# Attention's output projection: fp32 products instead of three f16 products each

**Profiler page.** One profiled execution on the slowest core, in us unless ns is written; L12 is line 12 of the kernel. 1 busy time (PEld: TensorE's weight loads), 2 busy tenths in 40 slices (PEclk: granted clock), 3 DMA queues, 4 the chain that ended last, 5 costly groups with the idle time before them and its releaser, 6 DMA issues.

```text
span 999.7 us, 32798 instructions
## 1 busy us (share of the span) xinstructions
PE 924.1 (92%) x13118; PEld 655.1 (66%) x13118; DVE 885.4 (89%) x1602; ACT 815.4 (82%) x1295; POOL 268.7 (27%) x211
## 2 busy tenths in 40 slices
PE   3889999999899999989999999999889989999995
PEld 2456667667566766756777676767566766777773
DVE  6999999999999999999999999999979898666663
ACT  5888899889899898989889888888689988666562
POOL 3023300002691003269000307104004262223222
PEclk9999999999999999999999999999899999999998
DMA  8700000070000018000001510001394464222321
GB/s 272 210 2 2 3 3 2 24 217 23 2 2 2 2 35 245 28 2 2 2 2 30 181 34 2 2 2 46 107 327 133 110 195 94 45 50 45 49 41 22
DMA packets 51457, 64.95 MB, mean 65 GB/s; under 512 B 3392, under 2 KB 47312, under 8 KB 51184
## 3 DMA queue, kind: packets, MB, share of 16 engines
q1 hardware_dynamic: 43648, 53.07, 17.3%
q0 software_dynamic: 7232, 9.60, 5.7%
q10 hardware_dynamic: 432, 0.19, 0.1%
HBM read 33.80 MB, written 29.05 MB: 63 GB/s over the span
## 4 chain that ended last, share of the span: by engine, by line
DVE 42%; PE 37%; ACT 12%; issue 5%; POOL 1%; DMA 1%; POOLq 0%; DVEq 0%; ACTq 0%; SPq 0%
DVE space L955 17%; DVE space L950 8%; DVE w L890 6%; PE ps L317 6%; PE ps L1414 5%; ACT space L773 4%; PE ps L309 3%; PE ps L1372 3%; PE ps L311 3%; PE ps L1477 3%; PE ps L310 3%; PE ps L319 3%; ACT space L766 2%; PE ps L1378 2%; PE ps L1431 2%
## 5 line engine op out<-in xcount | busy, mean ns | idle before, releaser
L955 DVE SCALAR_TENSOR_TENSOR space<-space 128x1024 f16<-128x1024 f16 x256 | 311.6, 1220 | 12.9 <-ACT space L773 12.3
L773 ACT ACTIVATE space<-space 128x1024 f16<-128x1024 f32 x256 | 267.9, 1056 | 67.0 <-DVE space L950 66.5
L766 ACT ACTIVATE space<-ps 128x1024 f32<-128x1024 f32 x256 | 247.6, 1024 | 13.7 <-PE ps L1414 13.5
L1431 PE MATMUL ps<-w,space 128*128 128x65 f16 x2048 | 212.1, 194 | 23.9 <-DVE space L955 17.4
L1431 PEld LDWEIGHTS ps<-w,space 128*128 128x128 f16 x2048 | 188.1, 98 | 51.0 <-issue 25.6
L1433 PE MATMUL ps<-w,space 128*128 128x64 f16 x2048 | 212.0, 193 | 0.0
L1435 PE MATMUL ps<-spare,space 128*128 128x65 f16 x2048 | 211.7, 194 | 0.0
L1433 PEld LDWEIGHTS ps<-w,space 128*128 128x128 f16 x2048 | 187.2, 98 | 10.0
L1414 PE MATMUL ps<-w 64*128 64x512 f16 x1536 | 189.2, 380 | 0.0
L1435 PEld LDWEIGHTS ps<-spare,space 128*128 128x128 f16 x2048 | 187.3, 97 | 0.0
L950 DVE TENSOR_SCALAR space<-space 128x1024 f32<-128x1024 f32 x256 | 167.5, 691 | 4.2 <-ACT space L766 3.3
(11 more groups left out here) (218 smaller groups left out, 1566.0 us busy)
## 6 DMA issues: line engine op xcount, KB each, us to landing
rows_by_expert<-blank SPq DMA_DIRECT2D x32, 530.0 KB, 10.6
w_even<-in_L_ffn_fc_w SPq DMA_DIRECT2D x12, 512.0 KB, 5.4
w_odd<-in_L_ffn_fc_w SPq DMA_DIRECT2D x12, 512.0 KB, 6.3
xf<-rows_by_expert SPq DMA_DIRECT2D x39, 132.5 KB
w_even<-in_ctx SPq DMA_DIRECT2D x4, 1024.0 KB, 6.0
space<-in_L_ffn_fc_w SPq DMA_DIRECT2D x8, 512.0 KB, 8.6
x<-in_x SPq DMA_DIRECT2D x4, 512.0 KB, 6.9
space<-in_L_xattn_Wkv SPq DMA_DIRECT2D x2, 1024.0 KB, 14.6
```

The costliest lines, as they stand in the source:

```text
L766: act.activation(expo[:, u % E_RING], ps[:, bank:bank + 2, :].rearrange("p a b -> p (a b)"), ACT.Exp, scale=DH ** -0.5, bias=math.log(LO_S ...
L773: act.activation(p_hi[:, u % P_RING], expo[:, u % E_RING], ACT.Copy, scale=1 / LO_SCALE).then_inc(hi_done, 1)
L955: dve.scalar_tensor_tensor(out=p_lo[:, u % P_RING], in0=p_hi[:, u % P_RING], scalar=-LO_SCALE, in1=expo[:, u % E_RING], op0=ALU.mult, op1= ...
L1431: pe.matmul(o_ps(h, n, OW), p_hi[:, slot, w], vals[:, parity, st, h, 0:OW], start=st == 0 and n == 0, stop=False, skip_group_check=True)
```

**Timings so far.**

- profiled execution: 1001.39 us
- its span in the trace: 999.7 us
- TensorE busy: 924.1 us (92%)
- VectorE busy: 885.4 us (89%)
- ScalarE busy: 815.4 us (82%)
- GpSimd busy: 268.7 us (27%)
- chain that ended last: VectorE 42%, TensorE 37%, ScalarE 12%, issue 5%

**Reference program.**

```
# x [4,512,256], ctx [4,1024,256], 16 heads of 64, INNER = 1024
lat = layernorm(layernorm(x)) ; c = layernorm(ctx)          # the second and third with weights and biases
q, k, v = lat @ Wq, *split(c @ Wkv)
attn = softmax(clip(q k^T / 8, -11, 11)) @ v                # per head, [4, 512, 1024] over all heads
x = x + attn @ Wo + bo                                      # Wo [1024, 256]: the part that is changed
x = x + mixture of experts(layernorm(x))                    # 8 experts, top 2, fc1 256->1024, gelu, fc2 1024->256
```

**Patch.** The output weights are loaded as fp32 straight to where they are used and are no longer scaled by 16 or split. ScalarE copies the transposed attention output from PSUM as fp32; VectorE's subtraction for its low half is gone. `project_out` makes one fp32 product where it made three f16 products. The bias's share takes the scale of 16 out, and VectorE's final addition no longer scales.

```diff
-    wo_hi, wo_lo = early(12288, [P, KI, D], F16), early(13312, [P, KI, D], F16)
+    wo = early(12288, [P, KI, D], F32)
...
-    attn_t = stage[:, 4096:].bitcast(F16).rearrange("p (c j n) -> p c j n", c=2, j=KI)
+    attn_t = stage[:, 4096:].rearrange("p (j n) -> p j n", j=KI)
...
-        sp.dma_start(wo_in, A["L0_xattn_Wo"].rearrange("(k p) n -> p k n", p=P)).then_inc(wo_loaded, 16)
+        sp.dma_start(wo, A["L0_xattn_Wo"].rearrange("(k p) n -> p k n", p=P)).then_inc(wo_loaded, 16)
...
-        def attn_hi(pair):
+        def attn_keep(pair):
             act.wait_ge(at_ready, pair + 1)
-            act.activation(attn_t[:, 0, pair % KI], ps[:, bank_of("attn", pair)], ACT.Copy).then_inc(at_hi, 1)
+            act.activation(attn_t[:, pair % KI], ps[:, bank_of("attn", pair)], ACT.Copy).then_inc(at_kept, 1)
...
-                    if u == 2:
-                        act.wait_ge(wo_loaded, 16)
-                        act.activation(wo_hi[:], wo_in, ACT.Copy, scale=W_SCALE).then_inc(w_hi_done, 1)
...
-        dve.memset(bo_share[:], 2 / P)
+        dve.memset(bo_share[:], 2 / (P * W_SCALE))
...
-        def attn_lo(pair):
-            dve.wait_ge(at_hi, pair + 1)
-            dve.tensor_tensor(attn_t[:, 1, pair % KI], ps[:, bank_of("attn", pair)], attn_t[:, 0, pair % KI],
-                              ALU.subtract).then_inc(at_lo, 1)
...
-            dve.scalar_tensor_tensor(out=tiles, in0=ps[:, bank_of("out", b, part, q)].rearrange("p (n d) -> p n d", d=D),
-                                     scalar=1 / W_SCALE, in1=tiles, op0=ALU.mult, op1=ALU.add).then_inc(y_added, 1)
+            dve.tensor_tensor(tiles, ps[:, bank_of("out", b, part, q)].rearrange("p (n d) -> p n d", d=D), tiles,
+                              ALU.add).then_inc(y_added, 1)
...
-                    if u == 2:
-                        dve.wait_ge(w_hi_done, 4)
-                        lo_of(wo_lo[:], wo_in, wo_hi[:], W_SCALE).then_inc(w_lo_done, 1)
...
-            pe.wait_ge(at_lo, b * KI + js[-1] + 1)
-            pe.wait_ge(w_lo_done, 4)
+            pe.wait_ge(at_kept, b * KI + js[-1] + 1)
+            pe.wait_ge(wo_loaded, 16)
...
-                    for term in range(3):
-                        ins = pe.matmul(out[:, i * D:(i + 1) * D], attn_t[:, (0, 1, 0)[term], j, n * P:(n + 1) * P],
-                                        (wo_hi, wo_hi, wo_lo)[term][:, j],
-                                        start=part > 0 and i == 0 and j == js[0] and term == 0,
-                                        stop=j == js[-1] and term == 2, skip_group_check=True)
+                    ins = pe.matmul(out[:, i * D:(i + 1) * D], attn_t[:, j, n * P:(n + 1) * P], wo[:, j],
+                                    start=part > 0 and i == 0 and j == js[0], stop=j == js[-1], skip_group_check=True)
```

More of the change, by code:

```diff
@@ L405, in program_parts @@
     attn = stage[:, 2048:2048 + 2 * NT * P].rearrange("p (r n i) -> p r n i", r=2, n=NT)
-    attn_t = stage[:, 4096:].bitcast(F16).rearrange("p (c j n) -> p c j n", c=2, j=KI)
+    attn_t = stage[:, 4096:].rearrange("p (j n) -> p j n", j=KI)
     wkv_in = stage[:, 0:KD * 2 * INNER].rearrange("p (k n) -> p k n", k=KD)
     wq_in = stage[:, 4096:6144].rearrange("p (k n) -> p k n", k=KD)
-    wo_in = stage[:, 6144:8192].rearrange("p (k n) -> p k n", k=KI)
     def second(at, words):
@@ L444, in program_parts @@
     pv_done, o_rec_done, attn_done = sem("pv_done"), sem("o_rec_done"), sem("attn_done")
-    at_ready, at_hi, at_lo, y_ready, y_added = sem("at_ready"), sem("at_hi"), sem("at_lo"), sem("y_ready"), sem("y_added")
+    at_ready, at_kept, y_ready, y_added = sem("at_ready"), sem("at_kept"), sem("y_ready"), sem("y_added")
     g_stats_done, g_moments, g_root_done, g_normed, g_twice_done = (
@@ L521, in emptied @@
         if kind == "attn":
-            return at_lo, at[0] + 1
+            return at_kept, at[0] + 1
         if kind == "turn":
@@ L793, in side @@
             if j == 1 and pair > 0:
-                attn_hi(pair - 1)
+                attn_keep(pair - 1)
             if b < LAST and (m, j) in TURN_AT:
@@ L861, in on_scalar @@
             if t == 0:
-                attn_hi(PAIRS - 1)
+                attn_keep(PAIRS - 1)
             if t + 2 < TILES:
@@ L1171, in side @@
                 proj_lo_part(pair + 1, CHUNK_AT[j])
-            if j == 1 and pair > 0:
-                attn_lo(pair - 1)
             if b < LAST and (m, j) in TURN_AT:
@@ L1303, in on_vector @@
             X.split(dve, t, 1)
-            if t == 0:
-                attn_lo(PAIRS - 1)
             if 0 < t <= 2 * (E - 1):
```

**Effect.** New time over old: 1.0048, so close to no change.

| | before | after |
|---|---|---|
| median of 5 runs | 1001.49 us (1001.19 to 1002.35) | 1006.89 us (1005.09 to 1007.72) |
| ratio | | 1.0048, 95% interval 1.0036 to 1.0059 |
| profiled execution, span in the trace | 1001.39 us, 999.7 us | 1007.14 us, 1005.3 us |
| TensorE, VectorE, ScalarE busy | 924.1, 885.4, 815.4 us | 938.9, 871.6, 815.0 us |

The change made the kernel slower, by about 5 us. Here is the chain that ended last on the page of the kernel after, by engine and by line (its shares of the whole span).

What follows compares the result with a forecast made beforehand. No engine alone was taken to bound attention; the chain of waits alternates between TensorE and VectorE, VectorE ahead. 14 us gained less 10 lost made about 4 us faster, 998 us, range 986 to 1010 us.

Steps and rivals of the forecast that it cites:

- the 14 us that were counted on: Whole kernel: 12 us gained from VectorE's dropped subtractions in attention plus 2 us from the weights' splitting passes at the start.
- what VectorE's relief is worth: Attention: 32 subtractions, 21.9 us of VectorE, go; VectorE ends last in a little over half, so 12 us gained.
- The price of the fp32 product: Attention's output products: one fp32 product takes 435 to 470 ns, 110 to 145 ns more; 14 to 18 us of TensorE.
- The share of it that is paid: Attention's output products: their groups lie on the chain about two thirds of the time, so 9 to 12 us lost.
- The weights' passes: Start of the kernel: dropping the splitting passes, 1.9 us on ScalarE and 2.3 us on VectorE, gains 2 us.
- The other side that was named: Output products: fp32 weight loads not hidden, 650 to 690 ns a product, kernel near 1012 us; chance of slower 0.27.

**Why the prediction was wrong.**

**The outcome.** The change adds 0.84 to 0.92 us of TensorE to each full group of eight output products, 12.2 us over the 31 pairs of heads before the last, and 8.85 us of that end up in the time. What it takes from VectorE and ScalarE gives back less than half of the 14 us that were counted on. With the removed work all put back, so that only the fp32 products were new, the kernel took 1013.12 us against 1002.71 us before, 10.4 us more; with the removed work gone it took 1006.70 us. So the products cost 10.4 us and the reliefs returned 6.4 us, and the kernel lost 4.0 us in these runs (ratio 1.0040) and about 5 us in the first ones (ratio 1.0048), where a gain of 4 us was forecast.

**The step that failed: what VectorE's relief is worth.** "VectorE ends last in a little more than half of the stage, so I count 12 us gained there", the forecast said. It took the 21.9 us of subtractions that VectorE no longer makes and multiplied them by VectorE's share of the chain of waits, a little more than half, for a gain of 12 us. Taking the subtractions alone out of the kernel before gained 3.6 us in the runs and 2.30 us over the 31 pairs of heads before the last; putting them alone back into the changed kernel cost 2.53 us over the same pairs. The share of the chain is an average over places, and this work stood at a place with little on the path: the VectorE instruction behind it needs an f16 copy by ScalarE that had ended only 0.35 us before VectorE got to it (0.34 to 0.45 us at all 30 subtractions of these pairs in the trace before), so about 0.35 us of each 0.68 us was the most that could be gained there, by estimate some 10 us in all. In most pairs this too was lost. Where it was followed through, ScalarE's next f16 copy stood behind its own exponentials and another copy and started when it had before: this pair, which has no output products, is 20.37 us long before and 20.38 us without the subtraction. Seven of the 31 pairs did shrink, by 0.3 to 0.6 us each, among them the first of batches 1 and 2, where VectorE leads the chain; the other five were not followed.

The Trainium skill (Perfetto Trace Analysis, Identifying the Most-Contended Engine) says to take the engine with the highest occupancy first, with another measure for TensorE, whose busy share it calls no good measure of how close one is to the peak. Between 60 and 740 us the trace before has VectorE busy 653.07 us and TensorE 650.00 us, so the rule by busy shares would have picked VectorE, and the runs show how little its relief brought.

**The price of the fp32 product was right.** The forecast put it at 435 to 470 ns from f16 products, fp32 transposes and the gate's fp32 records; it is 433 ns (eight in 3.46 us), and 442 ns in six groups (eight in 3.54 us). The Trainium skill (FP8 and Floating Point Precision, TensorE Precision Notes) states four passes through the array for true fp32; the trace agrees, 433 ns against 109 ns for one f16 product.

**The share of it that is paid came out right, in part by luck.** The forecast said that the groups of output products lie on the chain of waits about two thirds of the time, so 9 to 12 us lost. Four f16 products in place of three, as long as the fp32 product and with no work removed, took 9.6 us more, and over 31 pairs 8.47 of the 12.2 us added. But no group is paid for two thirds: nine of the 14 are paid for in full or nearly so, 0.69 to 1.06 us, one with 0.46 us, and four with nothing. Of those places one was followed: there VectorE led the chain, and TensorE, fallen behind over two pairs, caught up in the third, where it had been idle for 2.96 us before. The same way of counting, by share of the chain, gave about five times too much for VectorE's relief (12 us against 2.30 to 2.53 us over these pairs), so that its sum fits here is no proof of it. That the fp32 form does little other harm is shown by the near equality of the two: 8.85 us for fp32, 8.47 us for f16.

**The weights' passes were worth a little more than forecast.** Said were 2 us at the start; the first pair of heads shrank from 23.02 to 20.34 us, 2.68 us, and grew back to 23.02 us with the passes put back alone.

**The other side that was named did not happen.** It had the fp32 weight loads exposed, with the time near 1012 us. A load takes 190 ns, about twice the f16 load's 98 ns, and records follow every 216 ns, so it stays behind the streaming. The Trainium skill (TensorE: Matmul & The Clock Gate, Weight-path perf modes) says that fast weight load is off for fp32; the two load times agree with it.

**The sum as it came out,** over the 31 pairs: 8.85 us for the products less 5.22 us for the two reliefs is 3.63 us, and these pairs are 681.17 us long instead of 677.53 us, 3.64 us more. Of the 5.6 us between the two profiled spans the rest lies outside: 0.4 us less ahead of the first pair, 1.1 us more in the last pair up to the last output product, and 1.3 us more behind it, where the changed kernel's trace has one fall of the granted clock more. The changed kernel took 253.9 us for this last stretch with that fall and 252.3 us in a second trace without it, the kernel before 252.6 us, so the 1.3 us go with the fall and not with work that the change adds. What brings the fall about stays open.

**What to carry to other kernels.**

Before crediting work taken from an engine, look at the instruction behind it on that engine and ask what else it waits for, and when that came: here it came 0.35 us before, and no more than that could be gained of 0.68 us. With two engines both over 95% busy, as here, added work was paid unless the engine found a gap to catch up in before another had to wait for it, and removed work came back in only seven of 31 pairs; price the two by place, not by shares of the whole chain. Two one-time passes in series on two engines at the start, 4.2 us of work, were worth as much (2.61 us over these pairs) as 30 pieces inside the loop with 20.5 us of work together (2.30 to 2.53 us).

**What was not expected of the hardware.**

Within attention the loop repeats to a few hundredths of a microsecond: pairs of the kernels compared mostly agree to 0.01 to 0.03 us where nothing differs, so a trace settled differences of 2.5 us that the timed runs, with intervals of 1.1 to 1.7 us to either side, could not. And a copy from PSUM by ScalarE costs the same whether it writes f16 or fp32 (579 and 580 ns for 128x512).
